# Cross attention with an SSM convolution and a SwiGLU FFN in one kernel: idle TensorE transposes at the start, rows of x on another queue, and three pieces of work in another order

### What is the reference?

```python
def attention(k, v, q, ssm_kernel, D, head_dim=8):        # k = v = ctx, q = layernorm(x)
    k_, v_, q_ = (t.reshape(B, H, head_dim, L) for t in (k, v, q))     # H = 32 heads, L = 512
    kv = einsum('bhil,bhjl->bijhl', k_, v_)
    y = irfft(rfft(kv, n=2 * L) * rfft(ssm_kernel, n=2 * L))[..., :L]  # causal convolution along l
    out = y + kv * D[None, None, None, :, None]
    return einsum('bijhl,bhil->bjhl', out, q_)             # back to (B, 256, L)

def ffn(h):
    gate, up = split(einsum('bsh,oh->bso', h, w_gate_up), 2)
    return einsum('bsi,hi->bsh', silu(gate) * up, w_down)

x = x + attention(ctx, ctx, layernorm(x), ssm_kernel, D)
return x + ffn(layernorm(x))
```

### Which lines change?

Four things. TensorE issues 10 transposes of the identity into an unused PSUM bank ahead of the context's first transposes, and 28 behind them; ScalarE gets one small copy at the start, ahead of its first real work. The first rows of x (eight DMAs) are issued on SyncE's queue between the Toeplitz blocks of heads 0 and 1, no longer on ScalarE's. In slot 0 the query is transposed (and moved out of PSUM) ahead of head 0's last row block. In slot 8 head 8's last row block comes behind the transposes of the attention output, and in slot 9 head 9's last row block comes behind the transposes of the hidden rows; ScalarE's order follows.

```diff
+        idle = sb("idle", [P, 4])
...
+        def closing_row(s):
+
+            return s in (LAG - 1, LAG)
...
             load_toep(0)
+            for bb in range(BB):
+                for b in range(BLOCK_BATCHES):
+                    sp.dma_start(batch_of(acc_of(0, bb), b), batch_rows(x, 0, bb, b)).then_inc(x_loaded[bb], 16)
             load_toep(1)
...  ScalarE
-            for bb in range(BB):
-                for b in range(BLOCK_BATCHES):
-                    act.dma_start(batch_of(acc_of(0, bb), b), batch_rows(x, 0, bb, b)).then_inc(x_loaded[bb], 16)
+
+            act.wait_ge(consts_ready, 1)
+            nc.scalar.activation(idle[:, :], minus_half[:, :], ACT.Copy)
             evac_c(0)
...
                 if g is not None:
-                    for j in range(LB if late else LB - 1):
+                    for j in range(LB if late and not closing_row(s) and s > 0 else LB - 1):
                         evac_y(g, j)
+                if s == 0:
+                    evac_q(query_of(s))
+                    evac_y(g, LB - 1)
                 if context_of(s) is not None and late:
                     evac_c(context_of(s))
                 if hidden_of(s) is not None and late:
                     round_h(hidden_of(s))
+                if closing_row(s):
+                    evac_y(g, LB - 1)
...
-                if query_of(s) is not None:
+                if query_of(s) is not None and s > 0:
                     evac_q(query_of(s))
...  TensorE
+            def warm(count):
+
+                for _ in range(count):
+                    nc.tensor.transpose(ps[:, GATE_BANK, 0:P], ident[:, :], ident[:, :])
+
             pe.wait_ge(ident_ready, 4)
+            warm(10)
             transpose_c(0)
+            warm(28)
...
                 if g is not None:
-                    for j in range(LB if late else LB - 1):
+                    for j in range(LB if late and not closing_row(s) and s > 0 else LB - 1):
                         convolve(g, j)
+                if s == 0:
+                    transpose_q(query_of(s))
+                    convolve(g, LB - 1)
                 if context_of(s) is not None and late:
                     transpose_c(context_of(s))
                 if hidden_of(s) is not None and late:
                     transpose_h(hidden_of(s))
+                if s == LAG:
+                    convolve(g, LB - 1)
...
                 if post_of(s) is not None:
                     transpose_o(post_of(s))
+                if s == LAG - 1:
+                    convolve(g, LB - 1)
...
-                if query_of(s) is not None:
+                if query_of(s) is not None and s > 0:
                     transpose_q(query_of(s))
```

### Where does the old version spend its time?

One profiled execution on the slowest core, in us unless ns is written; L12 is line 12 of the kernel. 1 busy time (PEld: TensorE's weight loads), 2 busy tenths in 40 slices (PEclk: granted clock), 3 DMA queues, 4 the chain that ended last, 5 costly groups with the idle time before them and its releaser, 6 DMA issues.

```text
span 769.4 us, 9074 instructions
## 1 busy us (share of the span) xinstructions
PE 741.0 (96%) x3392; PEld 601.2 (78%) x3392; DVE 379.5 (49%) x514; ACT 230.8 (30%) x642; POOL 169.1 (22%) x154
## 2 busy tenths in 40 slices
PE   5897999999999999999999999999999999999996
PEld 3675778888888888888888888888888878888884
DVE  2889666565564545546345455545434532222222
ACT  2555434433343232332233222322222111111110
POOL 3423231112220222122122222212221111111110
PEclk9999999999999999999999999999999999999999
DMA  6142664676548854653345642634444446445522
GB/s 187 54 123 64 217 239 158 209 252 218 187 156 258 301 218 151 239 163 127 156 178 178 219 172 74 221 135 178 178 165 164 164 169 210 170 167 217 214 113 55
DMA packets 45499, 134.96 MB, mean 175 GB/s; under 512 B 6480, under 2 KB 14672, under 8 KB 37264
## 3 DMA queue, kind: packets, MB, share of 16 engines
q1 hardware_dynamic: 40368, 108.63, 40.7%
q10 hardware_dynamic: 5088, 25.76, 8.7%
HBM read 104.92 MB, written 29.44 MB: 175 GB/s over the span
## 4 chain that ended last, share of the span: by engine, by line
PE 91%; issue 3%; DVE 2%; ACT 2%; POOL 1%; POOLq 0%; DVEq 0%; ACTq 0%
PE ps L788 45%; PE ps L809 22%; PE ps L770 18%; PE ps L734 5%; POOL kv L408 0%; ACT qT L473 0%; ACT qT L472 0%; ACT ysb L452 0%; DVE prod L577 0%; DVE hT_lo L646 0%; DVE prod L573 0%; DVE oT L595 0%; ACT ysb L453 0%; ACT hT_hi L480 0%; DVE a_full L659 0%
## 5 line engine op out<-in xcount | busy, mean ns | idle before, releaser
L788 PE MATMUL ps<-hT_hi,gu_hi 128*128 128x512 f32 x512 | 209.7, 410 | 3.4 <-DVE hT_lo L646 3.4
L788 PE MATMUL ps<-hT_hi,gu_lo 128*128 128x512 f32 x512 | 199.8, 390 | 0.0
L788 PE MATMUL ps<-hT_lo,gu_hi 128*128 128x512 f32 x512 | 199.4, 389 | 0.0
L421 POOL TENSOR_TENSOR a_lo<-a_full,a_hi 128x512 fp32r<-128x512 f32 x64 | 82.2, 1284 | 514.6 <-ACT a_hi L503 514.6
L770 PE MATMUL ps<-kv,toep 128*128 128x288 f32 x640 | 171.8, 417 | 7.3 <-POOL kv L410 3.4
L770 PEld LDWEIGHTS ps<-kv,toep 128*128 128x128 f32 x640 | 119.7, 193 | 46.4 <-ACT ysb L454 12.6
L659 DVE TENSOR_TENSOR a_full<-ps,a_full 128x512 f32<-128x512 f32 x64 | 44.3, 692 | 196.6 <-PE ps L788 196.6
L668 DVE TENSOR_TENSOR acc<-ps,acc 128x512 f32<-128x512 f32 x128 | 88.2, 689 | 103.0 <-PE ps L809 103.0
L788 PEld LDWEIGHTS ps<-hT_hi,gu_hi 128*128 128x128 f32 x512 | 96.2, 188 | 23.5 <-DVE hT_lo L646 3.8
L788 PEld LDWEIGHTS ps<-hT_hi,gu_lo 128*128 128x128 f32 x512 | 96.1, 188 | 20.9
L788 PEld LDWEIGHTS ps<-hT_lo,gu_hi 128*128 128x128 f32 x512 | 96.3, 188 | 19.9
(11 more groups left out here) (48 smaller groups left out, 486.0 us busy)
## 6 DMA issues: line engine op xcount, KB each, us to landing
gu_hi<-gu_parts SPq DMA_DIRECT2D x24, 1024.0 KB, 7.2
gu_lo<-gu_parts SPq DMA_DIRECT2D x24, 1024.0 KB, 9.3
d_hi<-d_parts SPq DMA_DIRECT2D x24, 512.0 KB, 3.5
d_lo<-d_parts SPq DMA_DIRECT2D x24, 512.0 KB, 4.4
toep<-kpad SPq DMA_DIRECT2D x32, 256.0 KB, 3.5
wnat<-in_L_ffn_w_gate_up SPq DMA_DIRECT2D x32, 256.0 KB, 3.6
gu_parts<-gu_hi ACTq DMA_DIRECT2D x8, 1024.0 KB, 3.9
gu_parts<-gu_lo ACTq DMA_DIRECT2D x8, 1024.0 KB, 6.7
```

Of the source, the lines that this page charges most:

```text
L421: nc.gpsimd.tensor_tensor(lo, a_full[:, c, 0:columns(p)], hi.bitcast(F32), ALU.subtract).then_inc(a_split, 1)
L788: ins = nc.tensor.matmul(ps[:, UP_BANK if up else GATE_BANK, 0:columns(p)], w_gu[w % 2][a][:, at:at + P], hT_cols(b, steps[0], 0, columns( ...
```

### How long did it take before?

| what | before |
|---|---|
| median of 3 runs | 771.15 us |
| profiled execution: time, span | 771.68 us, 769.4 us |
| busy: TensorE, its weight loads, VectorE, ScalarE, GpSimd | 741.0, 601.2, 379.5, 230.8, 169.1 us |
| granted TensorE clock, mean of the execution | 0.997 |
| TensorE busy in 0 to 10, 10 to 20, 20 to 30 us | 2.20, 8.74, 8.24 us |
| TensorE busy in 60 to 70, 80 to 90, 90 to 100 us | 7.79, 8.28, 10.00 us |
| the eight issues of x's first rows on ScalarE's queue | 1.67 to 5.43 us |
| the chain that ended last | TensorE 91%, issue 3%, VectorE 2%, ScalarE 2% |

### Faster or slower?

The kernel needs nearly the same time, 0.18% less.

| | before | after |
|---|---|---|
| median of 20 runs each | 771.31 us (769.49 to 772.24) | 769.54 us (768.74 to 772.45) |
| ratio, 95% interval | 1 | 0.9982 (0.9974 to 0.9991) |
| span of the profiled execution | 769.4 us | 767.2 us |
| head 0's products start | 22.12 us | 20.07 us |
| the FFN's first matmul starts | 87.18 us | 84.76 us |

The busy times of the other engines are within 0.4 us of before; TensorE's is 743.5 us instead of 741.0 us, with 38 records more, the idle transposes.

The account below looks back on a forecast made before the run. TensorE is full from about 90 us, so only an earlier FFN start counts: 1.2 + 0.7 = 1.9 us, perhaps 0.4 more, about 2.2 us in all, giving 768.9 us, range 766.5 to 771.3.

Parts of the forecast that it names:

- What bounds it: Whole kernel: TensorE is full and untouched from about 90 us, so only an earlier first FFN matmul counts.
- that head 0's gain carries: Behind head 0's products: nothing waits for a DMA, so the estimated 1.2 us gained there carries on.
- Slots 8 and 9: Moved last row blocks of heads 8 and 9: FFN starts near 86.4 us instead of 87.18 us, 0.7 us gained.
- x as the new limit of the start: Start: x is issued behind the Toeplitz load at 7.1 to 7.5 us; its second half lands near 13, not 7.5.
- The 0.4 us set aside for quieter DMA engines: Start: perhaps 0.4 us more, as first context rows, kpad and the Toeplitz block share the DMA engines with nothing.
- Head 0's products 1.2 us earlier: Slot 0: normalising ends near 17.8 us and the products start near 20.9 us instead of 22.12 us.
- Idle transposes bring the clock up ahead of head 0: Start: idle transposes should raise the clock and make head 0's matmuls, ten in 8.08 us before, twice as fast.
- A query transposed behind all of head 0: Slot 0 before: the query is ready by 14.52 us, but its products wait until 22.12 us for its transposes.
- The strongest other side: Start: TensorE idles about 3 us, row block 3 and head 1 run at half speed: 773.5 us; slower got 0.08.

### Why was the prediction right, and where its steps were not?

The forecast was 768.9 us, within 766.5 to 771.3 us; 769.54 us was measured.

**The main cause.** The kernel became 1.8 us faster (771.31 to 769.54 us) because the first FFN matmul starts earlier: at 84.76 us instead of 87.18 us in the traces, and behind it the two kernels run alike (676.1 and 676.3 us up to the last matmul's start). Of these 2.42 us, 0.63 us come from slots 8 and 9, where the last row blocks of heads 8 and 9 now fill time in which TensorE waited. The other 1.79 us come from head 0, whose products start 2.05 us earlier. By the medians the three changes of order suffice for the gain: with them alone, without the idle transposes, the small copy and the move of x, the kernel took 769.70 us (768.70 to 770.28), beside 769.52 us (768.62 to 771.88) of the full change on the same chip. The 0.18 us between them is far less than either spread, so about 1 us either way for the other parts isn't excluded (an estimate from the intervals of the two ratios, 0.9978 to 0.9995 and 0.9978 to 0.9999). What the traces show of them is a steady start: with the orders alone head 0's products began at 20.93 us, in both traces of the full change at 20.07 us, and no earlier, since the late rows of x hold back the very query that was moved ahead.

**What bounds it: right; that head 0's gain carries: nearly.** The prediction said that TensorE is full from about 90 us on and that only the start of the FFN counts. All ten traces show it: from the FFN's first matmul to the start of the last one it takes 676.1 to 676.3 us in each. Of the 2.05 us by which head 0's products came earlier, 1.79 us reached slot 8; head 1's products came only 1.72 us earlier (25.45 instead of 27.17 us), for its first matmul starts at 19.99 us instead of 20.05 us, hardly earlier: head 0's last row block now ends just ahead of it, behind the late query.

**Slots 8 and 9, forecast at 0.7 us: right.** With this part alone the stretch from slot 8 to the FFN took 12.87 us instead of 13.51 us: 0.64 us. That the transposes of the attention output would find their reduction unfinished, and wait, was right too (0.61 us of idle TensorE). The time of that kernel, 770.64 us, agrees, but its ratio (0.9983 to 1.0002) does not exclude zero; the size rests on the trace.

**x as the new limit of the start: right, though the rows came sooner than forecast.** The second half of the first rows was forecast near 13 us and landed at 11.84 us. The kernel row was written to DRAM in 1.8 us instead of 2.7 us, so that the Toeplitz load was issued at 6.27 us instead of 7.10 us and the rows of x followed it. That comes from the move of x: with only the rows of x put back on ScalarE's queue, the row took 2.6 us again and the load was issued at 7.06 us. The 0.4 us set aside for quieter DMA engines was too small, for the load alone came 0.8 us earlier, and head 0 started at 9.94 us instead of 11.26 us; but an earlier head 0 is of no use while the query is late.

**Head 0's products 1.2 us earlier: the size of this step was off, by the row it started from.** They came 2.05 us earlier, at 20.07 us instead of the forecast 20.9 us: the query was normalised at 16.55 us, 1.25 us sooner than forecast, and from there it took 3.52 us instead of 3.1 us. But the distance is measured from a row that is one draw of several: the kernel before starts its products at 22.12 us in its own trace, and in a trace of a kernel with the very same start at 20.96 us, because TensorE came to full speed sooner there. This goes some way to explain why the traces show 2.4 us and the medians only 1.8 us: the two traced executions are 2.27 us apart (771.68 and 769.41 us). The gain depends on which executions are compared. On one chip, the runs with a mean granted clock of 0.999 took 769.56 to 770.08 us before (9 runs) and 768.62 to 768.97 us with the change (5 runs), 1.1 us apart between their medians. So it is in part luck that the forecast gain (its terms, 1.2, 0.7 and 0.4 us, add to 2.3 us, written as 2.2) came near the measured 1.8 us: x was sooner than forecast, and the start was counted from a late draw.

**"Idle transposes bring the clock up ahead of head 0": happens, and is worth nothing there.** Row blocks 0 to 2 took 3.23 us with the idle transposes and 4.92 us without. But the first half of the query isn't normalised until 16.0 us, and the products start at 20.07 and 20.08 us. The FFN starts at 84.22 us without the idle transposes, and at 84.22 us in the second trace of the kernel with them. Without them the kernel took 768.88 us, not more than the 769.54 us with them. What made the start steady is not the higher clock: the late query covers head 0 at either speed.

**"A query transposed behind all of head 0" as what is to be gained: the step that failed.** Putting the query ahead of the last row block pays if the query is ready first, as in the kernel before (ready at 14.5 us, row block 2 done at 17.4 us); there this order alone gave 770.68 us, 0.5 us less than the kernel before on its chip, with 0.1 to 1.5 us by the interval. The same change delays x, so that in the changed kernel TensorE is idle from 13.2 to 16.0 us with row block 3 ready to run, and then the products wait for it. With only this order undone, the last row block fills that idle time, the products start at 18.90 us and the FFN at 83.59 us, both 1.17 us earlier. The kernel took 767.85 us, 1.7 us less than the changed kernel on the same chip; among the runs with a granted clock of 0.999 it is 0.9 us between the medians, so part of the 1.7 us is the changed kernel's slower runs. The prediction had both facts, the late x and a TensorE idle for about 3 us waiting for the query, but took them only as a danger to the clock and did not ask whether the new order still served. The other cure works as well: with x early again and 14 idle transposes instead of 28, the products start at 18.40 us, the FFN at 83.11 us, and the kernel took 767.68 us.

**The strongest other side (the clock falls while TensorE waits for the query, 773.5 us): did not come.** TensorE was idle for 2.85 us and the row block behind it ran at full speed: its last eight records take 1.96 us on the chain, as fast as any later head.

**What stays open.** The changed kernel has runs at 770.8 to 772.5 us with a mean granted clock of 0.991 or 0.992, beside 0.999 in its fastest; of the 17 runs of the two kernels that have all the orders and no idle transposes none took over 770.3 us, nor did any of the five with the query put back. Where in such a run the clock falls can't be said, for none of them was traced. So it isn't shown that the idle transposes cost anything; that they win nothing at the start while the query is late is shown. What the small copy on ScalarE does by itself wasn't measured.

### What carries over to other kernels?

Before work is moved ahead of a wait, compare when its input is ready with when the work it overtakes could run, in the kernel as it will be after all parts of the change: one part (x later) turned another (query earlier) into a loss of 1.2 us in the traces. Warm-up work helps only if the engine's first real work is the last thing that anyone waits for, and it is real work itself: 28 transposes took 3.2 us in one execution and 5.75 us in that of a variant, and there they were the limit. When a stretch depends on when TensorE reaches full speed, a single trace of the kernel before is one draw; look for the same stretch in other traces before a gain is counted from it.

### What did the runs show of the hardware?

The time at which TensorE reaches full speed at the start differs between executions of the same code. Group of the convolution's matmuls in head 0 of the kernel before (count, then shortest, median and longest in ns, and first and last start):

```profile
L770 PE MATMUL ps<-kv,toep x20: 406/684/817, 11.3 to 18.9; 128*128 128x288 f32 x20
```

The longest take twice the 406 ns of the shortest, and yet the granted clock is 1.00 in this stretch of the record; only later in the same execution, behind idle time of TensorE, does the record show a stretch at half (columns: window, its length, TensorE's busy time, granted clock, DMA share, GB/s):

```profile
61.70:65.00 3.30, 3.23 (x12) 0.50 0.02 5
65.00:70.00 5.00, 4.31 (x18) 0.99 0.00 0
```

So at an execution's start the durations must be read, not the clock's row. 0.50 is the lower of TensorE's two levels, 1.2 GHz. The Trainium skill, "TensorE: Matmul & The Clock Gate", section "What's actually happening", says that the number of slow matmuls at the start changes from run to run of the same kernel; by that, the traces agree: head 0 with the same code took 8.08 and 6.82 us, and the 28 idle transposes of the changed kernel 3.22 and 4.98 us. The same page says in "Part 4: PE-mode transpose" that the full clock doesn't engage for transposes; here the measurement decides otherwise. In the first trace of the changed kernel TensorE had done nothing but transposes when its 28 ran in 3.22 us, 115 ns each, while the 10 at the start took 2.39 us, 239 ns each.

The same lottery is drawn once more at 60 us, in slot 6, behind 1.52 us in which TensorE is idle. The row of the changed kernel's first trace, then that of its second:

```profile
59.98 1.94 PE L747 MATMUL ps<-ident,xn 128*128 128x128 f32 x8 [1.52 <-ACT cT L472]
```

```profile
59.99 1.39 PE L747 MATMUL ps<-ident,xn 128*128 128x128 f32 x8 [1.52 <-ACT cT L472]
```

The head behind them takes 5.63 and 5.10 us, and the FFN starts at 84.76 and 84.22 us, though head 2 starts within 0.01 us in both. Of the ten traces of this study six have the slow stretch in slot 6, among them the trace of the kernel before and the first of the changed kernel, so that it cancels between these two.
